# Loading the third to sixth pair of expert weights over the row-product blocks, one block at a time

**Profile.** The page is one execution under the profiler, slowest core; times in us unless marked ns, Lnnn a source line. Parts: engine busy times, 40 slices in busy tenths (PEclk is TensorE's granted clock), DMA queues, the critical chain, the costliest instruction groups (busy, mean ns, idle before and its releaser), DMA issues. The chain is left out here.

```text
span 844.0 us, 12283 instructions
## 1 busy us (share of the span) xinstructions
PE 714.5 (85%) x3216; PEld 524.4 (62%) x3217; DVE 482.5 (57%) x1141; ACT 346.8 (41%) x492; POOL 423.1 (50%) x576
## 2 busy tenths in 40 slices
PE   4999899897489999998189999997989988889730
PEld 3778787685368888886066777663765656466210
DVE  5455454557526666666777777766574756552015
ACT  4223232325223333333236666653553645354105
POOL 1021313233504555556357777888574766654216
PEclk9999999999789999999579999997897989897955
DMA  9940402214183333335489999999999999988675
GB/s 350 386 168 0 151 1 69 81 34 190 77 301 109 111 128 132 129 115 187 161 279 350 276 268 282 287 290 303 270 293 287 312 264 291 281 255 239 181 206 217
DMA packets 60942, 175.37 MB, mean 208 GB/s; under 512 B 9326, under 2 KB 9582, under 8 KB 59376
## 3 DMA queue, kind: packets, MB, share of 16 engines
q1 hardware_dynamic: 42256, 126.04, 42.4%
q0 software_dynamic: 18656, 48.97, 22.9%
HBM read 130.80 MB, written 45.86 MB: 209 GB/s over the span
## 5 line engine op out<-in xcount | busy, mean ns | idle before, releaser
L560 PE MATMUL pb<-parts 128*128 128x512 f32 x576 | 138.7, 397 | 13.7 <-ACT parts L1259 10.2
L1508 POOL DMA_INDIRECT y_d<-obuf,idx x64 | 107.3, 1677 | 64.0 <-issue 29.8
L560 PEld LDWEIGHTS pb<-parts 128*128 128x128 f32 x576 | 108.2, 191 | 37.0 <-ACT parts L1259 9.8
L685 PE MATMUL pb<-parts,z_hi 128*128 x456 | 113.0, 403 | 3.9 <-issue 2.6
L685 PEld LDWEIGHTS pb<-parts,z_hi 128*128 128x128 f32 x456 | 85.9, 191 | 25.2 <-issue 6.5
L1349 ACT ACTIVATE obuf<-pb,wgt 128x512 f32<-128x512 f32 x64 | 44.0, 687 | 136.2 <-PE pb L800 98.7
L797 PE MATMUL pb<-raw,hT 128*128 (+1 forms) x128 | 77.3, 688 | 22.2 <-DMA wrest<-wffn_h 21.4
L800 PE MATMUL pb<-wrest,hT 64*128 64x512 f32 x128 | 80.3, 710 | 0.0
L1480 POOL DMA_INDIRECT gateT<-x_d,idx x48 | 55.1, 1149 | 38.9 <-issue 28.9
L1049 DVE TENSOR_TENSOR parts<-raw,z_hi 128x1536 f32 (+1 forms) x16 | 28.2, 1764 | 59.4 <-ACT z_hi L1320 59.4
L775 PE MATMUL pb<-parts,x_r 128*128 (+1 forms) x256 | 58.4, 352 | 0.0
(11 more groups left out here) (176 smaller groups left out, 1419.7 us busy)
## 6 DMA issues: line engine op xcount, KB each, us to landing
raw<-wffn_h SPq DMA_DIRECT2D x64, 768.0 KB, 7.0
raw<-wffn_h SPq DMA_DIRECT2D x32, 512.0 KB, 6.7
raw<-blocks_h SPq DMA_DIRECT2D x8, 1024.0 KB, 7.3
wrest<-wffn_h SPq DMA_DIRECT2D x32, 256.0 KB, 5.1
raw<-y_d SPq DMA_DIRECT2D x16, 512.0 KB, 5.8
xs_d<-z_raw SPq DMA_DIRECT2D x1, 4902.0 KB, 29.2
ubuf<-xs_d SPq DMA_DIRECT2D x19, 258.0 KB, 2.7
yT<-xs_d SPq DMA_DIRECT2D x19, 256.0 KB, 2.9
```

The costliest lines, as they stand in the source:

```text
L560: last = nc.tensor.matmul(bank[:, :], w[wp][:, k, m * P:(m + 1) * P], parts[:, bass.ds((b % 2) * BLOCK + xp + k * S, S)], start=(n + k == ...
L685: last = nc.tensor.matmul(bank[:, :], rows[xp][:, k * P:(k + 1) * P], parts[:, bass.ds(e * BLOCK + wp + k * D, D)], start=(n + k == 0), st ...
L1508: O.indirect_dma_start(y_d[y], bass.IndirectOffsetOnAxis(idx4[:, u, s:s + 1], 0), obuf[:, u % 2, s, :], None, bounds_check=T + P - 1, oob_ ...
```

**Old kernel.**

| what | value |
| --- | --- |
| median of 3 runs | 845.99 us |
| profiled execution, its time and its span | 845.86 us, 844.0 us |
| mean granted TensorE clock | 0.917 |
| PE busy | 714.5 us (85%) |
| DVE, ACT, POOL busy | 482.5, 346.8, 423.1 us |
| queue q1 (SyncE's loads and stores) | 126.04 MB, 42.4% of 16 engines' span |
| queue q0 (GpSimd's gathers and scatters) | 48.97 MB, 22.9% |
| load of `raw<-wffn_h`, 768 KB / 512 KB | 7.0 / 6.7 us to landing |

**Task.**

```python
x = _layernorm(x + _L0_attn_ref(x, Wq, Wv, Wg, Wo, beta, ln_g, ln_b))
x = _layernorm(x + _L0_xattn_ref(x, itok, ctx, ctx, ctx))
x = _layernorm(x + _L0_ffn_ref(x, gate_w, wg, wu, wd))
...
for e in range(4):                                  # _L0_xattn_ref, Wg = Wu = Wd = ctx, each 512 x 512
    g = silu(einsum('bsd,fd->bsf', x, Wg[e]))
    u = einsum('bsd,fd->bsf', x, Wu[e])
    y = einsum('bsf,df->bsd', g * u, Wd[e])
    out = where((expert_ids == e)[..., None], y, out)
...
E, K, H, I, CAP = 64, 8, 512, 192, 128              # _L0_ffn_ref
w, sel = top_k(softmax(x @ gate_w.T), K)
w = w / sum(w)
xin = zeros((E, CAP + 1, H)).at[eid, slot].set(x[tok])   # the first CAP tokens that chose each expert
h = silu(einsum('ech,ehi->eci', inp, wg)) * einsum('ech,ehi->eci', inp, wu)
out = einsum('eci,eih->ech', h, wd)
y = zeros((T, H)).at[tok].add(g)                         # g: rows of out times their weights w
```

**Modification.** Pair e + 2 is now loaded into the place of `ctx` block e as soon as the second product of tile NT + e - 1 is done (`dn_done` = 16 + e). Pairs 4 and 5 wait in addition for the landing of the gate, up and down weights of pairs 0 and 1, whose semaphores they share. The load of the last residual comes behind pair 2's in the queue, and the load of `wt` behind all four pairs.

```diff
             load_residual(2 * i + 1, 1)
+            def load_over_expert(e):
+                q = e + 2
+                sp.wait_ge(dn_done, NT + e)
+                if q >= U:
+                    for s in range(2):
+                        sp.wait_ge(wgu_l[q % U][s], 16)
+                    sp.wait_ge(wd_l[q % U], 16)
+                load_pair(q)
+
+            load_over_expert(0)
             load_residual(NS - 1, 0)
-
-            sp.wait_ge(dn_done, NS)
-            load_pair(2)
+            for e in range(1, XE):
+                load_over_expert(e)
 
             for par_ in range(2):
                 sp.wait_ge(scat2[par_], 16 * tiles2[par_])
             sp.dma_start(wt[:, :, :], x2_d[0:T, D:D + E].rearrange("(t p) e -> p t e", p=P)).then_inc(wt_l, 16)
-            load_pair(3)
-            sp.wait_ge(tok_made, U)
-            for q in range(U, RING):
-                for s in range(2):
-                    sp.wait_ge(wgu_l[q % U][s], 16)
-                sp.wait_ge(wd_l[q % U], 16)
-                load_pair(q)
```

More of the change, by code:

```diff
@@ L51 @@
 RAW = max(RING * WRING, NB * BLOCK)
-assert S == D and XE == 4 and XE * BLOCK <= (RING - 2) * WRING
+assert S == D and XE == 4 and XE * BLOCK <= (RING - 2) * WRING and BLOCK == WRING and NS == NT + XE - 1 and RING == XE + 2
 NEG = -3.0e38
```

**Estimate beforehand.** From 433 us on the prediction took the kernel to be bound by its transfers. It summed 846 - 5 (pairs) + 2 (end of the tiles) = 843 us, 8 in 10 between 835 and 851 us.

**After the run.** The edit cost 1.1% of the run time.

The changed kernel takes 852.91 us (median; 850.97 to 856.75) beside 844.79 us before; the ratio is 1.011, 95% interval [1.006, 1.0161], so it is slower by about 9 us. One of the four executions of the kernel before took 3850.41 us; it stands in the median of 844.79 us but not in the ratio, which sets 852.91 us against 843.58 us, the median of the other three. The profiled execution took 853.22 us, its span is 851.4 us (844.0 before), the mean granted clock 0.911.

The account below looks back on a forecast made before the run.

Parts of the forecast that it names:

- the size of the hold-up: End of the tiles: scatters of the last three tiles and the routing table land later, an estimated 2 us in all.
- The other side that the prediction named: Last three scatters and table each held up 3 to 4 us, first gather 12 us later, end near 853 us.
- The table's own load: Routing table's load, no longer sharing the engines with pair 3, was to return about 1 us.
- The gain in the pairs: Pair loop: the backlog at 444.8 us, 1 to 2 MB, is gained, 3 to 5 us at 359 GB/s; about 5 us taken.
- The step from the first turn to the second: SyncE's loads in the pair loop: the next step came 13.2 us later; TensorE's pace allows some 9.5 us.
- The prediction's own two estimates: Pair loop gain: 3 to 5 us from the backlog, and the step of 13.2 us against TensorE's 9.5 us.
- the moved 4.2 MB: Pairs 4 and 5, moved from behind 430 us into slices 18 and 19: 10.6 us of transfers, not all coming back.

**Why the prediction was wrong.**

The prediction was 843 us, a gain of 5 us in the loop over the pairs against a loss of 2 us at the end of the row-product tiles. Measured: 852.91 us, beside 844.79 us before (ratio 1.011).

**Main cause: the tiles' scatters are held up by the loads over them, and this makes the routing table 8.4 us late.** A tile's row buffer is written again two tiles later, and that write waits until the scatters of it have landed. In the changed kernel ScalarE could write 6.2 us after the issue of tile 14's scatter instead of 2.9 us, and 8.9 us after tile 15's instead of 3.3 us. The load of the routing table moved from 408.41 to 416.86 us, and the pairs' first down product from 440.49 to 449.62 us. From the table's load to the end of the span the two traces take 435.6 and 434.5 us, so in these two traces nothing behind it makes the changed kernel slower.

Three runs and a control show it, and a fourth run is divided. With a fourth row buffer, so that tile 17 waits for nobody, and all loads left in place, the ratio fell from 1.011 to 1.0003 (the kernel before with the same buffer: 0.9972). With pair 2 alone loaded over the tiles the table came 3.4 us late and the kernel took 1.0039 [0.9999, 1.0079] of the time. With pairs 2 and 3 alone the table came 7.6 us late and the kernel took 1.0114 of the time, as much as with the whole change. With pairs 3 to 5 held until tile 15's scatters had landed, the ratio fell to 1.0031 [0.9995, 1.0066], but in its one trace, the longest of twelve executions, the table's load came at 416.93 us, as late as in the changed kernel: the loads met the last tile's scatter instead. Why so late a table went with so small a loss stays open.

**The step that failed: the size of the hold-up.** The prediction put the later landing of the last scatters and of the table at "an estimated 2 us in all", 3 us less a return of 1 us. It was a guess without a row behind it; the table was 8.4 us late. One warning was in the rows: ScalarE already waited 1.9 to 2.9 us for a scatter before each row up to tile 17, so a row had no slack left, and any slowing of a scatter delays it at once. Nor did the scatters merely share the engines with the load: in the changed kernel GpSimd's queue moved nothing from 381 to 383 us, right behind the issue of tile 14's scatter, where it moved 0.52 MB in the kernel before, and its first packets moved from 383 us on, when pair 2's load was nearly through. With two scatters under load at twice to nearly three times their landing time (3.3 and 5.6 us more), the sum is 8.9 us, less 0.5 us by which the changed trace was ahead at tile 14's scatter: 8.4 us. The other side that the prediction named, held scatters and an end near 853 us, is what happened in kind, though with two scatters at 3.3 and 5.6 us, not three and the table at 3 to 4 us each. That its 853 us was met so closely is in part luck: it came from 12 us of delay less 5 us of gain.

**The table's own load gave nothing back.** The prediction took off 1 us because pair 3 no longer shares the engines with it. From its issue to the mask that VectorE makes of it, it took 4.90 us before and 4.88 us after.

**The gain in the pairs: right in kind, too large.** A turn is one round of SyncE's loads in the loop over the pairs; it waits until TensorE is through with a pair. The step from the first turn to the second was to shrink to TensorE's pace of 9.5 us, with the transfer engines idle for some 5 us before it. It shrank to 9.8 us, and they stood still from 448 to 452 us. But the 13.2 us of the one trace before was at the long end: in the four traces with pairs 4 and 5 loaded late (the kernel before, with the fourth row buffer, with pair 2 alone and with pairs 2 and 3 over the tiles) the step is 13.2, 11.5, 12.0 and 10.7 us, mean 11.9 us; in four with them early (the change, the change with the fourth buffer, the change with pairs 3 to 5 held, and the early landing without loads over a tile) it is 9.8 us each time. By this step that is 2 us of gain, not 5. The prediction's own two estimates were 3 to 5 us and 3.7 us (13.2 less 9.5), and it took the upper end. The times agree with so little: with the early landing alone, no load over a running tile, the kernel took 0.9987 [0.9961, 1.0013], and the change with pairs 4 and 5 put back late (1.0114) is no slower, clear of the noise, than the change with them early (1.011). A gain of a few us from the head start is neither shown nor excluded by the times.

**Where the moved 4.2 MB went.** Of the 10.6 us of transfers taken out of the busy stretch, most was given back at once: the loads of pair 7 stand in SyncE's queue behind the wait for TensorE to finish pair 0, so the engines went idle ahead of the first turn. The prediction had that. What is left open is the rest of the way to the end: in the four traces with pairs 4 and 5 late the fourth turn comes 36.3 to 40.2 us behind the first, though the kernels differ in nothing there, so the residue (8.4 - 2 = 6.4 us, against 9.3 us, interval 5 to 14 us, from the ratio) can't be followed turn by turn.

**What to carry to other kernels.**

Idle transfer engines aren't free bandwidth where a short transfer on a dependency chain runs beside the prefetch: look for the waits on small DMAs (here 1.9 to 2.9 us per tile on `y_d<-x1row`) in the stretch that a prefetch is to fill, and count each such transfer as landing 3 to 6 us later (measured here beside loads of 2.25 MB: 3.3 to 5.6 us), unless another buffer takes the wait away. And ask of a head start how far the ring lets it run: loads that only arrive sooner at a full ring leave the engines idle, and here 4.2 MB moved forward were worth some 2 us at the first step between two turns, and nothing in the time that stands clear of the noise. A single interval between two issues in one trace (13.2 us here, 10.7 to 12.0 us in three others with the same loads) is a weak base for a gain of a few us.

**What the runs showed of the hardware.**

A scatter of GpSimd (a tile's rows, 256 KB) that ScalarE could follow after 2.9 to 3.3 us took 6.1 to 6.8 us beside the load of one pair (2.25 MB), issued 4.5 to 4.6 us ahead of it, in five kernels; the next one took 7.5 us beside pair 3's load, issued 4.6 us ahead of it, and 8.9 us with pairs 4 and 5 queued behind that load, one trace each. Most of what it took longer is no slower transfer but a wait for the first packet: behind the issue of these scatters GpSimd's queue moved nothing for 2.6 to 4.0 us, while SyncE's was busy throughout, and in the kernel before its packets came at once (0.52 MB from 381 to 383 us). What ends this wait is not shown: where one pair's load was ahead, the packets came when it was nearly through; in the kernel with pairs 3 to 5 held back they came 4 us behind the issue of tile 16's scatter, with loads issued ahead of it still moving, in one trace. A scatter with no load moving beside it took 4.6 us in one trace, so a single landing time carries an uncertainty of more than 1 us.
